# The first stage's products laid with the summed index innermost, and the scalar harmonic moved behind the sums

## Chip, cores, metric

One core of one Trainium2 chip runs the whole program in one launch. The metric is device time in microseconds (us), the median of repeated runs. Engines: PE is TensorE, DVE is VectorE, ACT is ScalarE, POOL is GpSimd, SP is SyncE.

## What is computed

Two graph layers with a layer norm ahead of each, on 3125 nodes of 32 features and 53125 edges. The change concerns the first layer. Cut to it:

```python
h = relu(edge_feat @ W1 + b1)                       # 64 per edge
w = (h @ W2 + b2).reshape(e, 4, 8, 8)               # four 8x8 matrices per edge
w_000, w_011, w_101, w_110 = w[:, 0], w[:, 1], w[:, 2], w[:, 3]
s = node[:, :8]; v = node[:, 8:].reshape(n, 8, 3)
s_e, v_e = s[src], v[src]                           # gathered by edge
sh0, sh1 = edge_sh[:, 0], edge_sh[:, 1:4]           # scalar harmonic, vector harmonic
m0 = ALPHA * (einsum('ei,eio->eo', s_e * sh0, w_000) + C110 * einsum('eim,em,eio->eo', v_e, sh1, w_110))
m1 = ALPHA * (einsum('ei,em,eio->eom', s_e, sh1, w_011) + einsum('eim,eio->eom', v_e * sh0, w_101))
out0, out1 = segment_sum(m0, dst), segment_sum(m1, dst)
```

The sum over i (8 terms) is what is laid innermost.

## The kernel before

The 53125 edges are sorted by target node and cut into 425 tiles of 125 edges, one edge per partition; five tiles are a group, so the first stage walks 85 groups. Every tile of data per group has two buffers, taken in turn by even and odd groups. All order is written by hand: five engine programs, each in its own order, joined by counting semaphores. In the formulas below n is the group's number, and "wait_ge(x, n - 1)" means that x has been counted for group n - 2.

- **POOL** (`gather`, L363 on): for each group five indirect DMAs (L373), one per tile, fetch the source nodes' rows of 32 floats into `gath`. Ahead of a group it waits for the offsets (`src_copied`) and for the last readers of the buffer two groups back: `d_read` (DVE's `factor_d`) and `factors_ready` (ACT's `factors`).
- **ACT**: `relu` of the hidden layer (L465), `factors` (L498: gathered row times sh0, into `z_av`; L500: a copy of the plain scalars into `z_sd`), `copy_src` (L456: offsets for a later gather), one-hot rows of the targets (L471, L478).
- **PE**: per step `hidden` of group n + 2 (L629), `weights` of group n + 1 (L642, five 125x256 results in PSUM), `window` of group n (L654: messages times one-hot rows, summed over the group).
- **DVE** (`messages`), per group n in this order: `sum_factor_d` of n (L882), `add_window` of n - 2 (L869), `times_sh1` of n - 1 (L916), `products` of n (L892, L894, L898, which read the weights from PSUM), `factor_d` of n + 1 (L876, the first reader of a gathered group), `sum_products` of n (L908).

`prod` holds 6 paths of 8x8 products per tile. It is written as (i, o), and L908 sums it through a view that swaps the two:

```python
vec.tensor_reduce(msg[s][:, :, 0:SUMS].rearrange("p t (c o) -> p t c o", c=PATHS),
                  prod[:, :, :, :, :].rearrange("p t c i o -> p t c o i"), AX_X, ALU.add)
```

After the 85 groups PE adds the self-interaction (L678) around the last two windows, and sums are turned (L611) and added to x. The second and third stages (L719 to L743, L1003 to L1025) walk the same edges in another way and are not touched. POOL gathers there too (L404), by offsets that ACT copies (L532).

Of the kernel before, what the change touches and what calls it, by code (L numbers as in the profile page):

```python
# [14 lines left out]
ACT = mybir.ActivationFunctionType  # L15
AX_X = mybir.AxisListType.X
# [3 lines left out]
MUL = 8  # L20
# [50 lines left out]
def gnn(nc, x_in, src_in, dst_tiles_in, dst_groups_in, ef_t_in, sh_in, w1_in, b1_in, w2_in, si0_in, si1_in,  # L71
        sage1_in, sage1_b_in, sage2_in, sage2_b_in, const_in, columns_in, out):
    ctx = ExitStack()
    with ctx:
# [18 lines left out]

        w1 = sb("w1", [128, HID0])
        b1 = sb("b1", [HID0, 1])
        w2 = sb("w2", [128, WCOLS])
        si = sb("si", [128, FEAT])
        sage1 = sb("sage1", [128, HID1])
# [35 lines left out]
        ef = [sb(f"ef{s}", [128, GEDGES]) for s in range(2)]  # L134
        hid = [sb(f"hid{s}", [128, GEDGES]) for s in range(2)]
        dprod = sb("dprod", [TILE, GROUP, 3, MUL])
        z_av = [sb(f"z_av{s}", [TILE, GROUP, FEAT]) for s in range(2)]
        z_sd = [sb(f"z_sd{s}", [TILE, GROUP, 2, MUL]) for s in range(2)]
        distance = [sb(f"distance{s}", [TILE, GROUP, WINDOW]) for s in range(2)]
        prod = sb("prod", [TILE, GROUP, PATHS, MUL, MUL])  # L140
        msg = [sb(f"msg{s}", [TILE, GROUP, ROWS]) for s in range(2)]
# [37 lines left out]
        filled = sem("filled")  # L179
        eps_ready = sem("eps_ready")  # L180
        si_zeroed = sem("si_zeroed")
        sage_filled = sem("sage_filled")
        src_step = sem("src_step")
        zeroed = sem("zeroed")
# [156 lines left out]
        @block.gpsimd  # L341
        def _(pool):
            gps = nc.gpsimd

            gps.memset(eps[:, :], EPS).then_inc(eps_ready, 1)
            gps.memset(si[:, :], 0.0).then_inc(si_zeroed, 1)
            gps.memset(ones[:, :], 1.0)
            gps.memset(w1[:, :], 0.0)
            gps.memset(ef[0][:, :], 0.0)
            gps.memset(ef[1][:, :], 0.0)  # L350
            gps.memset(sage2[:, :], 0.0)
            gps.memset(w2[:, :], 0.0).then_inc(zeroed, 1)
            gps.memset(h1_t[:, :], 0.0)
            for s in range(2):
                gps.memset(msg[s][:, :, DEG:ROWS], 1.0)
                gps.memset(hid[s][:, :], 1.0)
            gps.memset(acc[:, :], 0.0).then_inc(filled, 1)
            gps.memset(stack[:, :], 0.0)
            gps.memset(parts[:, :, ROWS:128], 0.0)
            gps.memset(row_hot[:, :, TILE:128], 0.0).then_inc(sage_filled, 1)  # L360
            n_pass = passes(pool)

            def gather(group):  # L363

                i, n, s, use, _, third = group(0)
                pool.wait_ge(src_copied, n + 1)
                if third:
                    pool.wait_ge(d_read, n - 1)
                    pool.wait_ge(factors_ready, n - 1)
                pool.wait_ge(table_in[0], 16)  # L370
                pool.nop(nofuse=True)
                for t in range(GROUP):
                    pool.indirect_dma_start(  # L373
                        out=gath[s][:, t, :], out_offset=None, in_=tables[0],
                        in_offset=bass.IndirectOffsetOnAxis(ap=src_slot[s][:, t:t + 1], axis=0),
                    ).then_inc(gathered[s], 16)

            def end(group, j):
                pool.wait_ge(added[0], (j + 1) * GROUPS)

            over_groups(pool, n_pass, nothing, gather, end)

            for ph in (1, 2):

                high, mid, low = (parts[:, :, k * FEAT:(k + 1) * FEAT] for k in range(PARTS))
                pool.wait_ge(h_ready[1] if ph == 1 else y_ready, 1)
                gps.tensor_copy(high, h[:, :, :]).then_inc(parts_step, 1)
                pool.wait_ge(parts_step, (ph - 1) * 3 + 1)
                gps.tensor_tensor(xc[:, :, :], h[:, :, :], high, ALU.subtract).then_inc(parts_step, 1)
                pool.wait_ge(parts_step, (ph - 1) * 3 + 2)  # L390
                gps.tensor_copy(mid, xc[:, :, :]).then_inc(parts_step, 1)
                pool.wait_ge(parts_step, (ph - 1) * 3 + 3)
                gps.tensor_tensor(low, xc[:, :, :], mid, ALU.subtract).then_inc(parts_ready[ph - 1], 1)

                def unit(u, n, k, last, ph=ph):

                    for s, q in enumerate(POOLED):
                        pool.wait_ge(pool_src_ready[ph - 1][s], n + 1)
                        if k:
                            pool.wait_ge(summed[ph], turn(n - 1, q))  # L400
                        pool.wait_ge(table_in[ph], 16)
                        pool.nop(nofuse=True)
                        for t in range(GROUP):
                            pool.indirect_dma_start(  # L404
                                out=pool_rows[s][:, t, :], out_offset=None, in_=tables[ph],
                                in_offset=bass.IndirectOffsetOnAxis(ap=pool_src[s][:, t:t + 1], axis=0),
                            ).then_inc(pool_in[ph - 1][s], 16)

                def end(j, n, ph=ph):
                    pool.wait_ge(added[ph], n * UNIT)  # L410

                over_units(pool, n_pass, nothing, unit, end)

        @block.scalar
        def _(act):
# [3 lines left out]
            act.wait_ge(zeroed, 1)  # L419
            act.dma_start(w1[0:FEAT, :], w1_in).then_inc(par_in, 16)  # L420
            act.dma_start(b1[:, :], b1_in).then_inc(par_in, 16)
            act.dma_start(w2[0:HID0 + 1, :], w2_in).then_inc(par_in, 16)
            act.dma_start(sage1[:, :], sage1_in).then_inc(par_in, 16)
            act.dma_start(sage1_b[:, :], sage1_b_in).then_inc(par_in, 16)
            act.dma_start(sage2[0:HID1, 0:2 * FEAT], sage2_in).then_inc(par_in, 16)
# [20 lines left out]
            std_and_table(0)  # L446
            n_pass = passes(act)
            act.wait_ge(par_in, PAR_IN)
            act.wait_ge(graph_in, GRAPH_IN)

            def copy_src(group):
# [39 lines left out]
            def factors(group):  # L491
# [3 lines left out]
                if third:  # L495
                    act.wait_ge(weights_read, n - 1)
                for t in range(GROUP):
                    nc.scalar.activation(z_av[s][:, t, :], gath[s][:, t, :], ACT.Copy,  # L498
                                         scale=sh_all[:, bass.ds(i * GROUP + t, 1), 0])
                nc.scalar.copy(z_sd[s][:, :, 0, :], gath[s][:, :, 0:MUL]).then_inc(factors_ready, 1)  # L500

            def ahead(group):

# [88 lines left out]
        def _(pe):  # L592
# [24 lines left out]
            n_pass = passes(pe)  # L617
            pe.wait_ge(par_in, PAR_IN)
            pe.wait_ge(filled, 1)
            pe.wait_ge(h_t_ready[0], 1)  # L620
            for ph in range(3):
                def hidden(group):
# [161 lines left out]
        def _(dve):  # L784
# [94 lines left out]
            def sum_factor_d(group):  # L879
                i, n, s, use, _, _ = group  # L880
                dve.wait_ge(d_read, n + 1)
                vec.tensor_reduce(z_sd[s][:, :, 1, :], dprod[:, :, :, :].rearrange("p t m i -> p t i m"), AX_X,  # L882
                                  ALU.add).then_inc(d_ready, 1)

            def products(group):
# [3 lines left out]
                dve.wait_ge(d_ready, n + 1)  # L889
                dve.wait_ge(factors_ready, n + 1)  # L890
                dve.wait_ge(weights_ready, n + 1)
                vec.tensor_tensor(prod[:, :, 0, :, :], w[:, :, 0:64].rearrange("p t (i o) -> p t i o", i=MUL),  # L892
                                  z_av[s][:, :, 0:MUL].unsqueeze(3).to_broadcast([TILE, GROUP, MUL, MUL]), ALU.mult)
                vec.tensor_tensor(  # L894
                    prod[:, :, 1:4, :, :].rearrange("p t m i o -> p t (m i) o"),
                    w[:, :, 64:128].rearrange("p t (m n) -> p t m n", m=1).to_broadcast([TILE, GROUP, 3, 64]),
                    z_av[s][:, :, MUL:FEAT].unsqueeze(3).to_broadcast([TILE, GROUP, 3 * MUL, MUL]), ALU.mult)
                vec.tensor_tensor(prod[:, :, 4:6, :, :].rearrange("p t c i o -> p t (c i) o"),  # L898
                                  w[:, :, 128:256].rearrange("p t (i o) -> p t i o", o=MUL),
                                  z_sd[s][:, :, :, :].rearrange("p t c i -> p t (c i)").unsqueeze(3)  # L900
                                  .to_broadcast([TILE, GROUP, 2 * MUL, MUL]), ALU.mult).then_inc(weights_read, 1)

            def sum_products(group):
                i, n, s, use, _, third = group
                if third:
                    dve.wait_ge(summed[0], n - 1)
                dve.wait_ge(weights_read, n + 1)
                vec.tensor_reduce(msg[s][:, :, 0:SUMS].rearrange("p t (c o) -> p t c o", c=PATHS),  # L908
                                  prod[:, :, :, :, :].rearrange("p t c i o -> p t c o i"), AX_X,
                                  ALU.add).then_inc(products_summed, 1)  # L910

            def times_sh1(group):

                i, n, s, use, _, _ = group
                dve.wait_ge(products_summed, n + 1)
                vec.tensor_tensor(msg[s][:, :, SUMS:SH_SUMS].rearrange("p t (m o) -> p t m o", m=3),  # L916
                                  msg[s][:, :, 4 * MUL:5 * MUL].unsqueeze(2).to_broadcast([TILE, GROUP, 3, MUL]),
                                  sh_all[:, bass.ds(i * GROUP, GROUP), 1:4].unsqueeze(3)
                                  .to_broadcast([TILE, GROUP, 3, MUL]), ALU.mult).then_inc(msg_ready, 1)

            def messages(group):

# [11 lines left out]
            for ph in range(3):  # L934
                sums = stack if ph == 1 else acc
                done(vec.tensor_copy(base[:, :], base0[:, 0, :]))
                if ph == 0:
# [37 lines left out]
                    for k in range(BLOCKS // TURNED):  # L975
# [2 lines left out]
                        got = psum[:TILE, k, 0:TURNED * ROWS].rearrange("p (b r) -> p b r", r=ROWS)  # L978
                        scalars = x[:, a:z, 0:MUL]
                        vectors = x[:, a:z, MUL:FEAT].rearrange("p b (o m) -> p b m o", m=3)  # L980
                        for s_row, v_row in ((0, MUL), (5 * MUL, SUMS)):
                            vec.tensor_tensor(scalars, scalars, got[:, :, s_row:s_row + MUL], ALU.add)
                            done(vec.tensor_tensor(vectors, vectors, got[:, :, v_row:v_row + 3 * MUL]
                                                   .rearrange("p b (m o) -> p b m o", m=3), ALU.add))
# [141 lines left out]
```

## Time and profile before

| what | value |
|---|---|
| median of 3 runs | 1300.75 us (1298.85 to 1302.65) |
| span of the profiled execution | 1303.3 us |
| its other time | the results give none; only its span is known |
| busy PE / DVE / ACT / POOL | 958.4 / 1003.0 / 582.2 / 962.0 us |
| first gather starts / last gather starts | 30.4 / 674.6 us |
| mean granted clock of PE | 0.858 |

Busy times are sums over all stages. The first stage lies between the first and the last gather, with a head of some 30 us ahead of it and a tail of some 19 us until its last sum (L869) is added. A group of the first stage is read from the stretch of the timeline in which its gathers, DVE's work and PE's work stand side by side.

### The profile page before, as it was taken

To read this page: it belongs to the slowest core of one execution; us is meant where nothing else is said; L and a number is where in the kernel's file an instruction comes from. 1 tells how busy PE (TensorE), PEld (TensorE's weight loads), DVE (VectorE), ACT (ScalarE), POOL (GpSimd) and SP (SyncE) were. 2 spreads that over 40 slices of the span, in tenths; PEclk is the share of its full clock that TensorE was granted. 3 is DMA by queue.
4 is the path that set the end of the run, shared out by engine and by line. 5 is a ranking of instruction groups with operands and counts; after the bars stand their busy time and mean duration, and the time that the engine had idled before them with its cause. 6 is when DMAs were issued, how large, how long until landed. Compare 5 with 4: busy or idle time off the path is not lost.

```text
span 1303.3 us, 26906 instructions
## 1 busy us (share of the span) xinstructions
PE 958.4 (74%) x7016; PEld 637.4 (49%) x7016; DVE 1003.0 (77%) x1995; ACT 582.2 (45%) x1980; POOL 962.0 (74%) x794
## 2 busy tenths in 40 slices
PE   2676767777777767777786787777777588778774
PEld 1454545545554545555465454444545255455443
DVE  6588888888888888888887968676753977777762
ACT  2444554554445455445441444444442254445441
POOL 4878787878788787878752688788782678888873
PEclk9788898888878888888875889999987698999997
DMA  2111111111111111111101111111110011111111
GB/s 95 22 21 21 23 22 21 24 21 21 21 24 21 21 24 21 21 21 24 21 12 28 32 12 11 11 11 11 11 12 4 19 13 11 11 11 11 11 11 19
DMA packets 31117, 25.48 MB, mean 20 GB/s; under 512 B 23045, under 2 KB 23488, under 8 KB 30996
## 3 DMA queue, kind: packets, MB, share of 16 engines
q0 software_dynamic: 24480, 13.13, 9.6%
q1 hardware_dynamic: 5452, 10.30, 3.0%
q10 hardware_dynamic: 1160, 1.74, 0.5%
q8 instruction: 12, 0.20, 0.1%
q14 instruction: 13, 0.11, 0.0%
HBM read 22.67 MB, written 1.61 MB: 19 GB/s over the span
## 4 chain that ended last, share of the span: by engine, by line
PE 15%; POOL 13%; issue 12%; DMA 12%; DVE 5%; ACT 1%; DVEq 1%; POOLq 0%; ACTq 0%
POOL pool_rows L404 11%; DMA pool_rows<-table,pool_src 9%; PE psum L719 6%; PE psum L743 3%; POOL gath L373 3%; DMA gath<-table,src_slot 2%; DVE column_hot L1025 2%; PE psum L730 1%; PE psum L654 1%; PE psum L629 1%; PE psum L775 1%; PE psum L678 1%; DVE row_hot L1023 1%; PE psum L611 1%; PE psum L771 1%
## 5 line engine op out<-in xcount | busy, mean ns | idle before, releaser
L373 POOL DMA_INDIRECT gath<-table,src_slot x425 | 516.1, 1214 | 146.8 <-issue 112.9
L404 POOL DMA_INDIRECT pool_rows<-table,pool_src x340 | 422.6, 1243 | 119.2 <-issue 94.5
L719 PE MATMUL psum<-column_hot,row_hot 125*128 125x432 bf16 x1530 | 315.0, 362 | 18.5 <-DVE column_hot L1025 12.3
L1025 DVE TENSOR_SCALAR column_hot<-columns,key 125x1200 bf16<-125x1200 int16 x510 | 307.6, 603 | 0.0
L908 DVE TENSOR_REDUCE msg<-prod 125x240 f32<-125x1920 f32 x85 | 306.6, 3607 | 0.1
L1023 DVE TENSOR_SCALAR row_hot<-columns,src_p 125x125 bf16<-125x125 int16 x510 | 184.9, 363 | 119.1 <-PE psum L719 118.8
L642 PE MATMUL psum<-w,hid 128*125 128x256 f32 x850 | 252.5, 453 | 1.2 <-DVE prod L898 1.2
L654 PE MATMUL psum<-hot,msg 125*96 125x48 f32 x850 | 104.4, 277 | 164.4 <-DVE msg L916 162.6
L719 PEld LDWEIGHTS psum<-column_hot,row_hot 125*128 125x128 bf16 x1530 | 152.5, 105 | 148.0 <-issue 35.7
L465 ACT ACTIVATE hid<-psum,b 64x500 f32<-64x500 f32 (+1 forms) x170 | 78.7, 511 | 314.0 <-PE psum L629 314.0
L642 PEld LDWEIGHTS psum<-w,hid 128*125 128x125 f32 x850 | 185.7, 228 | 53.7 <-issue 17.7
L654 PEld LDWEIGHTS psum<-hot,msg 125*96 125x96 f32 x850 | 93.8, 190 | 195.5 <-DVE msg L916 194.9
L471 ACT ACTIVATE distance<-const,dst_rel 125x48 f32<-125x48 f32 x765 | 189.2, 326 | 0.5
L629 PE MATMUL psum<-ef,w 128*64 128x500 f32 (+1 forms) x340 | 141.8, 554 | 3.2 <-ACT h_t L442 2.2
L552 ACT CAST counts<-psum 128x432 f16<-128x432 f32 x102 | 52.9, 519 | 158.8 <-PE psum L719 158.3
L743 PE MATMUL psum<-pool_hot,pool_rows 125*32 125x48 f32 x680 | 45.9, 220 | 95.1 <-DMA pool_rows<-table,pool_src 95.1
L498 ACT ACTIVATE z_av<-gath,sh_all 125x32 f32<-125x32 f32 x425 | 98.9, 311 | 11.5 <-DMA gath<-table,src_slot 11.0
L730 PEld LDWEIGHTS psum<-counts,parts 125*128 125x128 bf16 x2550 | 78.7, 96 | 40.8 <-DVE stack L1003 16.4
L730 PE MATMUL psum<-counts,parts 125*128 125x48 f16 x2550 | 82.0, 184 | 22.0 <-DVE stack L1003 12.1
L876 DVE TENSOR_TENSOR dprod<-gath,shc_all 125x120 f32<-125x120 f32 x85 | 24.3, 285 | 94.9 <-DMA gath<-table,src_slot 94.9
L894 DVE TENSOR_TENSOR prod<-psum,z_av 125x960 f32<-125x960 f32 x85 | 97.2, 1144 | 0.0
L629 PEld LDWEIGHTS psum<-ef,w 128*64 128x64 f32 x340 | 48.0, 163 | 77.0 <-issue 70.6
(109 smaller groups left out, 640.2 us busy)
## 6 DMA issues: line engine op xcount, KB each, us to landing
gath<-table,src_slot POOLq DMA_INDIRECT x425, 2.7
ef<-in_ef_t_dram SPq DMA_DIRECT2D x85, 78.1 KB, 2.0
pool_rows<-table,pool_src POOLq DMA_INDIRECT x340, 2.7
table<-h ACTq DMA_DIRECT2D x3, 390.6 KB
inv_deg<-inv_row SPq DMA_DIRECT2D x1, 1171.9 KB, 7.2
sh_all<-in_sh_dram SPq DMA_DIRECT2D x1, 830.1 KB
x<-in_x_dram SPq DMA_DIRECT2D x1, 390.6 KB
out_dram<-h ACTq DMA_DIRECT2D x1, 390.6 KB
```

What stands on the lines that cost most here:

```text
L373: pool.indirect_dma_start(out=gath[s][:, t, :], out_offset=None, in_=tables[0], in_offset=bass.IndirectOffsetOnAxis(ap=src_slot[s][:, t:t ...
L404: pool.indirect_dma_start(out=pool_rows[s][:, t, :], out_offset=None, in_=tables[ph], in_offset=bass.IndirectOffsetOnAxis(ap=pool_src[s][: ...
L471: last = nc.scalar.activation(to[:, t, :], iota[:TILE, :], ACT.Abs, bias=dst_rel[:, bass.ds(i * GROUP + t, 1)])
L498: nc.scalar.activation(z_av[s][:, t, :], gath[s][:, t, :], ACT.Copy, scale=sh_all[:, bass.ds(i * GROUP + t, 1), 0])
L629: last = nc.tensor.matmul(ps, w1[:, :], ef[s][:, a:z], start=True, stop=True)
L642: last = nc.tensor.matmul(weights_ps[s][:, t, :], hid[s][:, t * TILE:(t + 1) * TILE], w2[:, :], start=True, stop=True)
L654: last = nc.tensor.matmul(window_ps, msg[s][:, t, :], hot[s][:, t, :], start=(t == 0), stop=(t == GROUP - 1))
L719: last = nc.tensor.matmul(counts_ps[c][:, i, 0:z - a], row_hot[:, e, :], column_hot[:, e, a:z], start=(t == 0), stop=(t == GROUP - 1))
L730: last = nc.tensor.matmul(counted_ps, parts[:, b, :], counts[c][:TILE, b * WINDOW:(b + 1) * WINDOW], start=(b == 0), stop=(b == BLOCKS - 1))
L908: vec.tensor_reduce(msg[s][:, :, 0:SUMS].rearrange("p t (c o) -> p t c o", c=PATHS), prod[:, :, :, :, :].rearrange("p t c i o -> p t c o i ...
L1023: vec.tensor_scalar(row_hot[:, e, 0:TILE], columns[:TILE, 0:TILE], src_p[:, bass.ds(tile, 1)], None, ALU.is_equal)
L1025: vec.tensor_scalar(column_hot[:, e, :], columns[:TILE, :], key[:, bass.ds(tile, 1)], None, ALU.is_equal).then_inc(edges_hot[ph - 1], 1)
```

## The change

The weights W2 are loaded into a tile of their own, and two ACT copies write them into `w2` with i innermost and with the matrices in the order 000, 011, 101, 110, so that PE's 256 columns come out that way. The products are written with i innermost, three instructions of 640, 320 and 960 elements per partition where there were 320, 960 and 640. The first reads the gathered scalars as they lie in `gath`, not scaled by sh0; so L500's copy is gone, `factors` scales only the 24 vector features (`z_v`), and a new multiply scales the 8 sums of path 000 by sh0. Because `products` now reads `gath`, the gather also waits for `weights_read`.

```diff
+        w2_in_sb = sb("w2_in_sb", [HID0 + 1, WCOLS])
-        z_av = [sb(f"z_av{s}", [TILE, GROUP, FEAT]) for s in range(2)]
-        z_sd = [sb(f"z_sd{s}", [TILE, GROUP, 2, MUL]) for s in range(2)]
+        z_v = [sb(f"z_v{s}", [TILE, GROUP, 3 * MUL]) for s in range(2)]
+        z_d = [sb(f"z_d{s}", [TILE, GROUP, MUL]) for s in range(2)]
...
                     pool.wait_ge(factors_ready, n - 1)
+                    pool.wait_ge(weights_read, n - 1)
...
-            act.dma_start(w2[0:HID0 + 1, :], w2_in).then_inc(par_in, 16)
+            act.dma_start(w2_in_sb[:, :], w2_in).then_inc(par_in, 16)
...
             act.wait_ge(par_in, PAR_IN)
+            for pair in range(2):
+                last = nc.scalar.copy(
+                    w2[0:HID0 + 1, pair * 128:(pair + 1) * 128].rearrange("p (c o i) -> p c o i", c=2, i=MUL),
+                    w2_in_sb[:, :].rearrange("p (k c i o) -> p k c o i", k=2, c=2, i=MUL)[:, :, pair, :, :])
+            last.then_inc(w2_ready, 1)
...
-                    nc.scalar.activation(z_av[s][:, t, :], gath[s][:, t, :], ACT.Copy,
-                                         scale=sh_all[:, bass.ds(i * GROUP + t, 1), 0])
-                nc.scalar.copy(z_sd[s][:, :, 0, :], gath[s][:, :, 0:MUL]).then_inc(factors_ready, 1)
+                    last = nc.scalar.activation(z_v[s][:, t, :], gath[s][:, t, MUL:FEAT], ACT.Copy,
+                                                scale=sh_all[:, bass.ds(i * GROUP + t, 1), 0])
+                last.then_inc(factors_ready, 1)
...
             pe.wait_ge(filled, 1)
+            pe.wait_ge(w2_ready, 1)
...
+                vec.tensor_tensor(prod[:, :, 0:2, :, :].rearrange("p t c o i -> p t (c o) i"),
+                                  w[:, :, 0:128].rearrange("p t (o i) -> p t o i", i=MUL),
+                                  spread_o(gath[s][:, :, 0:MUL], 2), ALU.mult)
+                vec.tensor_tensor(prod[:, :, 2:3, :, :].rearrange("p t c o i -> p t (c o) i"),
+                                  w[:, :, 192:256].rearrange("p t (o i) -> p t o i", i=MUL),
+                                  spread_o(z_d[s][:, :, :], 1), ALU.mult)
...
+                    prod[:, :, 3:6, :, :].rearrange("p t m o i -> p t (m o i)"),
+                    w[:, :, 128:192].rearrange("p t (m n) -> p t m n", m=1).to_broadcast([TILE, GROUP, 3, 64]),
+                    spread_o(z_v[s][:, :, :].rearrange("p t (m i) -> p (t m) i", m=3), 1),
+                    ALU.mult).then_inc(weights_read, 1)
...
-                                  prod[:, :, :, :, :].rearrange("p t c i o -> p t c o i"), AX_X,
-                                  ALU.add).then_inc(products_summed, 1)
+                                  prod[:, :, :, :, :], AX_X, ALU.add).then_inc(products_summed, 1)
...
-                                  .to_broadcast([TILE, GROUP, 3, MUL]), ALU.mult).then_inc(msg_ready, 1)
+                                  .to_broadcast([TILE, GROUP, 3, MUL]), ALU.mult)
+                vec.tensor_tensor(msg[s][:, :, 0:MUL], msg[s][:, :, 0:MUL],
+                                  sh_all[:, bass.ds(i * GROUP, GROUP), 0:1].to_broadcast([TILE, GROUP, MUL]),
+                                  ALU.mult).then_inc(msg_ready, 1)
```

POOL's loop over the groups, an odd group and part of the next turn, before; each row of five DMAs is shown as one and four:

```order
L368 REGISTER_ALU [waits src_copied]
L373 DMA gath<-table,src_slot 125x32 [waits table_in0,d_read,factors_ready]
L373 DMA gath<-table,src_slot 125x32 x4
L366 REGISTER_ALU
L373 DMA gath<-table,src_slot 125x32 [waits table_in0,factors_ready,src_copied,d_read]
L373 DMA gath<-table,src_slot 125x32 x4
```

The same place now:

```order
L370 REGISTER_ALU [waits src_copied]
L376 DMA gath<-table,src_slot 125x32 [waits table_in0,weights_read,d_read,factors_ready]
L376 DMA gath<-table,src_slot 125x32 x4
L368 REGISTER_ALU
L376 DMA gath<-table,src_slot 125x32 [waits weights_read,table_in0,factors_ready,src_copied,d_read]
L376 DMA gath<-table,src_slot 125x32 x4
```

Nothing moved there; the first gather of each group waits for one semaphore more, `weights_read`, which the last product of the group two back counts.

DVE's loop over the groups, one group from its first reduce to its sum of products, before (`z_sd` and `dprod` belong to `factor_d`, `acc` to the window):

```order
L869 ISA [waits summed0]
L869 TENSOR_TENSOR acc<-acc,psum 96x48
L916 ISA [waits products_summed]
L916 TENSOR_TENSOR msg<-msg,sh_all 125x5x24
L892 TENSOR_TENSOR prod<-psum,z_av 125x5x64 [waits weights_ready,factors_ready,d_ready]
L894 TENSOR_TENSOR prod<-psum,z_av 125x5x192
L898 TENSOR_TENSOR prod<-psum,z_sd 125x5x128
```

The same place now:

```order
L879 ISA [waits summed0]
L879 TENSOR_TENSOR acc<-acc,psum 96x48
L930 ISA [waits products_summed]
L930 TENSOR_TENSOR msg<-msg,sh_all 125x5x24
L934 ISA
L934 TENSOR_TENSOR msg<-msg,sh_all 125x5x8
L906 TENSOR_TENSOR prod<-psum,gath 125x5x128 [waits weights_ready,factors_ready,d_ready]
L909 TENSOR_TENSOR prod<-psum,z_d 125x5x64
L912 TENSOR_TENSOR prod<-psum,z_v 125x5x192
```

One multiply of 5x8 elements stands new between `times_sh1` and the products, and the products stand in another order of size.

## Rows read from the trace of the kernel before

**Rows 1.** The page's busy times: busy us (share of the span) xinstructions.

```profile
PE 958.4 (74%) x7016; PEld 637.4 (49%) x7016; DVE 1003.0 (77%) x1995; ACT 582.2 (45%) x1980; POOL 962.0 (74%) x794
```

**Rows 2.** POOL's gather line: duration ns, then its idle time, releaser, us, times.

```profile
L373 POOL DMA_INDIRECT gath<-table,src_slot x425: 1206/1212/1368, 30.4 to 674.6; - x142
...
  issue: 112.9, 370
```

**Rows 3.** Timeline of one group, POOL and DVE: start us, us, engine, line.

```profile
311.36 1.21 POOL L373 DMA_INDIRECT gath<-table,src_slot  x1 [0.30 <-issue]
...
312.74 0.28 DVE L876 TENSOR_TENSOR dprod<-gath,shc_all 125x120 f32<-125x120 f32 x1 [1.21 <-DMA gath<-table,src_slot]
...
312.94 3.60 DVE L908 TENSOR_REDUCE msg<-prod 125x240 f32<-125x1920 f32 x1
...
315.92 1.21 POOL L373 DMA_INDIRECT gath<-table,src_slot  x1 [0.30 <-issue]
...
316.65 0.20 DVE L869 TENSOR_TENSOR acc<-acc,psum 96x48 f32 x1
316.76 0.28 DVE L916 TENSOR_TENSOR msg<-msg,sh_all 125x120 f32<-125x120 f32 x1
316.95 0.49 DVE L892 TENSOR_TENSOR prod<-psum,z_av 125x320 f32<-125x320 f32 x1
...
318.42 0.82 DVE L898 TENSOR_TENSOR prod<-psum,z_sd 125x640 f32<-125x640 f32 x1
...
318.96 1.21 POOL L373 DMA_INDIRECT gath<-table,src_slot  x1 [0.31 <-issue]
```

**Rows 4.** Groups of instructions by line: busy us, mean ns of one, idle.

```profile
L908 DVE TENSOR_REDUCE msg<-prod 125x240 f32<-125x1920 f32 x85 | 306.6, 3607 | 0.1
L894 DVE TENSOR_TENSOR prod<-psum,z_av 125x960 f32<-125x960 f32 x85 | 97.2, 1144 | 0.0
L892 DVE TENSOR_TENSOR prod<-psum,z_av 125x320 f32<-125x320 f32 x85 | 40.9, 482 | 6.4 <-PE psum L642 5.2 <-ACT z_sd L500 0.8
L478 ACT ACTIVATE hot<-distance 125x240 f32<-125x240 f32 x85 | 34.2, 403 | 5.4
L882 DVE TENSOR_REDUCE z_sd<-dprod 125x40 f32<-125x120 f32 x85 | 23.6, 278 | 0.0
L500 ACT COPY z_sd<-gath 125x40 f32<-125x40 f32 x85 | 18.0, 212 | 0.0
L442 ACT COPY h_t<-psum 32x500 f32<-32x500 f32 (+1 forms) x7 | 6.1, 1130 | 3.3 <-PE psum L602 3.3
L806 DVE TENSOR_REDUCE stat<-x 125x25 f32<-125x800 f32 x2 | 2.0, 977 | 0.0
```

**Rows 5.** Timeline of the third stage's first gather and what released it.

```profile
1016.11 0.20 ACT L532 COPY pool_src<-src_all 125x5 uint32<-125x5 uint32 x1 [17.93 <-DVE base_row L851]
...
1017.21 1.24 POOL L404 DMA_INDIRECT pool_rows<-table,pool_src  x1 [1.18 <-ACT pool_src L532]
```

**Rows 6.** DVE's waits in the first stage: us in total, times, longest.

```profile
DVE dprod L876 <- DMA gath<-table,src_slot: 94.9, 85, 7.3
...
DVE prod L892 <- PE psum L642: 5.2, 13, 0.8
```

**Rows 7.** Timeline of the first stage's start.

```profile
29.00 0.37 ACT L456 COPY src_slot<-src_all 125x5 uint32<-125x5 uint32 x2
...
30.36 1.37 POOL L373 DMA_INDIRECT gath<-table,src_slot  x1 [17.50 <-ACT src_slot L456]
```

**Rows 8.** Timeline of the first stage's end, PE and DVE.

```profile
674.41 1.05 PE L654 MATMUL psum<-hot,msg 125*96 125x48 f32 x10
...
677.62 7.67 PE L678 MATMUL psum<-si,h_t 32*125 32x32 f32 x32
...
687.71 0.28 DVE L916 TENSOR_TENSOR msg<-msg,sh_all 125x120 f32<-125x120 f32 x1
...
691.32 1.83 PE L654 MATMUL psum<-hot,msg 125*96 125x48 f32 x10
```

More of the change, by code:

```diff
@@ L181, in gnn @@
         si_zeroed = sem("si_zeroed")
+        w2_ready = sem("w2_ready")
         sage_filled = sem("sage_filled")
@@ L881, in sum_factor_d @@
                 dve.wait_ge(d_read, n + 1)
-                vec.tensor_reduce(z_sd[s][:, :, 1, :], dprod[:, :, :, :].rearrange("p t m i -> p t i m"), AX_X,
+                vec.tensor_reduce(z_d[s][:, :, :], dprod[:, :, :, :].rearrange("p t m i -> p t i m"), AX_X,
                                   ALU.add).then_inc(d_ready, 1)
@@ L891, in products, with spread_o @@
                 dve.wait_ge(weights_ready, n + 1)
-                vec.tensor_tensor(prod[:, :, 0, :, :], w[:, :, 0:64].rearrange("p t (i o) -> p t i o", i=MUL),
-                                  z_av[s][:, :, 0:MUL].unsqueeze(3).to_broadcast([TILE, GROUP, MUL, MUL]), ALU.mult)
-                vec.tensor_tensor(
[L895 to L901, printed above, removed]
+                def spread_o(z, n):
+                    return z.unsqueeze(2).to_broadcast([TILE, z.shape[1], n * MUL, MUL])
+                vec.tensor_tensor(prod[:, :, 0:2, :, :].rearrange("p t c o i -> p t (c o) i"),
[4 more added lines that the diff above has]
+                                  spread_o(z_d[s][:, :, :], 1), ALU.mult)
+                vec.tensor_tensor(
+                    prod[:, :, 3:6, :, :].rearrange("p t m o i -> p t (m o i)"),
+                    w[:, :, 128:192].rearrange("p t (m n) -> p t m n", m=1).to_broadcast([TILE, GROUP, 3, 64]),
+                    spread_o(z_v[s][:, :, :].rearrange("p t (m i) -> p (t m) i", m=3), 1),
+                    ALU.mult).then_inc(weights_read, 1)
             def sum_products(group):
@@ L916, in times_sh1 @@
                 vec.tensor_tensor(msg[s][:, :, SUMS:SH_SUMS].rearrange("p t (m o) -> p t m o", m=3),
-                                  msg[s][:, :, 4 * MUL:5 * MUL].unsqueeze(2).to_broadcast([TILE, GROUP, 3, MUL]),
+                                  msg[s][:, :, MUL:2 * MUL].unsqueeze(2).to_broadcast([TILE, GROUP, 3, MUL]),
                                   sh_all[:, bass.ds(i * GROUP, GROUP), 1:4].unsqueeze(3)
-                                  .to_broadcast([TILE, GROUP, 3, MUL]), ALU.mult).then_inc(msg_ready, 1)
+                                  .to_broadcast([TILE, GROUP, 3, MUL]), ALU.mult)
+                vec.tensor_tensor(msg[s][:, :, 0:MUL], msg[s][:, :, 0:MUL],
+                                  sh_all[:, bass.ds(i * GROUP, GROUP), 0:1].to_broadcast([TILE, GROUP, MUL]),
+                                  ALU.mult).then_inc(msg_ready, 1)
             def messages(group):
@@ L980, in _ @@
                         vectors = x[:, a:z, MUL:FEAT].rearrange("p b (o m) -> p b m o", m=3)
-                        for s_row, v_row in ((0, MUL), (5 * MUL, SUMS)):
+                        for s_row, v_row in ((0, 3 * MUL), (2 * MUL, SUMS)):
                             vec.tensor_tensor(scalars, scalars, got[:, :, s_row:s_row + MUL], ALU.add)
```

## Prediction

> **What bounds the kernel now.** I read the page's busy times first, then POOL's gather line, then one group on the timeline, then the waits, and last the start and the end of the first stage.
>
> The busy times [rows 1] suggest DVE: 1003.0 us, the longest of all, with POOL at 962.0. But these are sums over three stages, so the stage that is changed has to be looked at alone. There the gather line decides [rows 2]: 425 gathers, the median 1212 ns, the longest 1368, and between them idle time put down to "issue", 112.9 us in 370 gaps, which is 0.30 us each. A gather every 1.21 + 0.30 = 1.515 us, five to a group: 7.58 us. On the timeline [rows 3] the first gather of one group starts at 311.36 and the first of the next at 318.96: 7.60 us. 425 x 1.515 is 644 us, and the first and the last gather start 644.2 us apart [rows 2]. So POOL issues without a break from the first group to the last, and it sets the pace. DVE's side says the same: before each of 85 `factor_d` (L876) it sits idle until the gathered rows land, 94.9 us in all [rows 6].
>
> So an engine that is busier over the whole run is still not the bound of this stage, and what DVE saves there only makes it wait longer for the gather, unless something ties POOL back to DVE. The change adds just such a tie.
>
> **The sum over i (L908).** It takes 3607 ns for 1920 elements [rows 4], 1.80 ns an element after a start of 0.15 us (that start from L894 and L892: 1144 ns for 960 elements and 482 for 320 give 1.034 ns an element, and leave 151 ns). L806, which sums runs that lie together, takes 977 ns for 800 elements. From it 1120 elements more at 1.034 ns make 2135 to 2150 ns; I take **2.15 us**. The lower bound is that rate itself, since no row of this size beats it. The upper bound is 3.61, no change: L882 sums 120 elements through a swapped view too and takes 278 ns, which is the full rate (151 + 124), so a swapped view alone does not prove the cost. What L908 has besides is eight far elements per sum instead of three. I take the lower end because L806 is nearest in length and layout. Saved: 3.61 - 2.15 = 1.46 us a group.
>
> The Trainium skill bears on this ("Vector Engine (DVE) Microarchitecture Reference", measured stream behaviour on trn2): a source that hops with every element costs 1.73 ns a column, one that comes in runs of adjacent words 1.054. By its figures the sum would be about 2.1 us, an estimate from that page. L908's 1.80 agrees with the rule, L882's 278 ns does not show it.
>
> **The products.** Still 640, 320 and 960 elements from PSUM, at the same rate: 0. A run of eight read again in place of one element read eight times could only matter if the rate changed, and L806 reads runs at full rate.
>
> **The new multiply by sh0.** 40 elements per group on DVE. The neighbours L869 and L916 start 0.11 us apart [rows 3], so it costs **0.11 us** a group between the sum and the products; the upper bound is the whole of a small instruction, 0.20 [rows 3]. It also holds `msg_ready`, and with it PE's window and what PE does next, back by as much; this is inside the 1.46 saved ahead of it.
>
> **ACT's copy (L500).** Gone, 212 ns a group, and five factors of 24 instead of 32. ACT was late for the products in 0.8 us of 85 groups [rows 4]: 0.
>
> **The new wait of the gather.** The gather of group n + 2 may now start only when the products of group n have been read from its buffer. Behind it on POOL stand all later gathers, and everyone waits for those, so a delay here is never made up. How late would it be? Two numbers are needed. First, the lead that a gather needs after its releaser: the offsets of the third stage's first gather were copied by 1016.11 + 0.20 = 1016.31, and it started at 1017.21 [rows 5], **0.90 us** later, though POOL had nothing else to do. Second, when the products end: the group whose rows have landed at 312.74 has its products done at 318.42 + 0.82 = 319.24 [rows 3]; the gather begun at 311.36 is that of the next group, and that of the group after it starts at 318.96. With DVE as it is, the wait would end at 320.14, 1.18 us late. With the faster sum and the added multiply, products end at 319.24 - 1.46 + 0.11 = 317.89, and the wait ends at 318.79: in time, but by **0.17 us** only.
>
> That is an ordinary group. In 13 of the 85 the products also waited for PE's weights, 5.2 us in all [rows 6], 0.40 each. PE runs from a message to the weights that follow it without regard to POOL, so this wait remains. In those groups the new wait is late by 0.40 - 0.17 = 0.23 us: 13 x 0.23 = **3.0 us**. Bounds: nothing, if the lead of 0.90 is shorter for an engine that is working on the gather before; 53 us if the sum gains nothing (below).
>
> **The head.** Two ACT copies of 65x128 stand ahead of the first `copy_src`. The first offsets are copied at 29.00 and the first gather follows at 30.36 [rows 7], with ACT as its releaser, so they shift everything. L500 (40 elements, 212 ns) and L478 (240, 403) [rows 4] give 0.955 ns an element: 0.30 us for 128, **0.6 us** for two. With the slow rate of L442's scattered view (500 elements, 1130) it would be 0.4 each; starts that overlap by 0.1 would bring the two to 0.4.
>
> **The tail.** When the gathers are over, PE is the chain. The window of the third last group starts at 674.41 on its message, and from there PE goes on: weights, self-interaction (677.62, 7.67 us), window, self-interaction, and the last window at 691.32 [rows 8]. The last message is there at 687.71 + 0.28, 3.3 us early, so the last two sums' saving is hidden; only the one ahead of 674.41 counts: 1.46 - 0.11 = **1.35 us** less.
>
> Sum: + 0.6 + 3.0 - 1.35 = +2.25 us. On the profiled execution's span of 1303.3 that is 1305.5. That span is 2.55 above the median of the runs, 1300.75, and the sum laid on the median gives **1303.0 us**. A change under 0.3%, 3.9 us, can't be told from none in this kernel. The later stages run the same instructions and are counted at 0.
>
> **Rivals.**
> 1. *Forecast: the wait is late in the slow groups only, or in none.* +2.25; without any lateness -0.75, so 1300.0 to 1303.0. For it: the margin of 0.17. Chance 0.55 (0.40 with some lateness, 0.15 with none).
> 2. *The wait is late in every group* (slower). Since the lateness of one group passes to the gather two on, an excess d in every group costs 83 / 2 = 41 x d. It decides when the sum takes more than 2.15 + 0.17 = 2.32 us, or the lead more than 1.07. With the sum at 2.5 us: 0.18 x 41 = 7.4, and the slow groups up to 5.2 more: 12.6 + 0.6 - 1.35 = +11.9, 1312.6. With the sum unchanged: (1.18 + 0.11) x 41 = 53, 1353. For it: so thin a margin made of three numbers. Against: 2.15 and 0.11 come from plain rows. Chance 0.36.
> 3. *DVE's gain counts in full*: 85 x 1.35 = 115 us, 1186. Against it is the unbroken row of gathers [rows 2]. Chance 0.02.
> 4. *The added multiply holds POOL up.* It has two inputs in SBUF. If each of 85 stopped POOL for its 0.19 us, that is 16 us: 1316. Against: L916, which has two such inputs, runs at 316.76 inside the gather that started at 315.92, and that gather takes 1.21 like its neighbours [rows 3]. Chance 0.04. The Trainium skill has this rule ("SBUF — State Buffer", who interferes with whom): a DVE instruction with two SBUF inputs contends with a GpSimd instruction that reads SBUF. The trace shows nothing of it here.
>
> Another gain that I don't see has 0.03.
>
> **Chances and range.** Faster by over 0.3%: rival 3 and the unseen, 0.05. Within: 0.55. Slower: rivals 2 and 4, 0.40. The range begins a little under the case without lateness, 1298.5, and ends at 1311, short of the sum at 2.5 us; about 0.07 lies under it and 0.13 over it. The forecast's own range is 1299 to 1304.6.
>
> **What would show it.** The sum at 2.1 to 2.2 us, the products' three instructions at the old rates, and DVE's idle time ahead of `factor_d` grown from 1.1 to some 2.4 us a group, about 210 us in all, show the first steps right. For the wait: the gaps between gathers stay 0.30, save for some 13 that are longer by a few tenths, put down to the last product; the span from the first to the last gather grows from 644.2 to 647 us. If it grows by more than 6, the wait is late in ordinary groups, and the place to look is the sum's length and the distance from the products' end to the gather's start. The first gather should start at about 31.0. I am wrong most likely in the margin of 0.17 us: it is the difference of times forty times its size.

## The result, and the profile after

The changed kernel takes 1308.35 us (median of 16 runs, 1304.53 to 1312.74) against 1302.57 of before (16 runs): a ratio of 1.0047, 95% interval 1.0035 to 1.0059. In a second set of runs, on another chip, it was 1.0055 (1.0036 to 1.0073). It is slower by about 6 us; 2.25 were forecast.

The page's busy times after, which answer to [rows 1]:

```profile
PE 963.6 (74%) x7016; PEld 636.4 (49%) x7016; DVE 886.7 (68%) x2080; ACT 573.1 (44%) x1897; POOL 959.4 (73%) x794
```

DVE is busy for 116 us less, and the kernel is slower. The groups of instructions by line say where the 116 us went (busy us, mean ns of one, idle before); they answer to [rows 4]:

```profile
L923 DVE TENSOR_REDUCE msg<-prod 125x240 f32<-125x1920 f32 x85 | 182.3, 2144 | 0.1
L912 DVE TENSOR_TENSOR prod<-psum,z_v 125x960 f32<-125x960 f32 x85 | 97.2, 1143 | 0.0
L906 DVE TENSOR_TENSOR prod<-psum,gath 125x640 f32<-125x640 f32 x85 | 69.3, 815 | 6.7 <-PE psum L652 6.0 <-ACT z_v L507 0.6
L909 DVE TENSOR_TENSOR prod<-psum,z_d 125x320 f32<-125x320 f32 x85 | 40.5, 476 | 0.0
L886 DVE TENSOR_TENSOR dprod<-gath,shc_all 125x120 f32<-125x120 f32 x85 | 24.7, 291 | 213.6 <-DMA gath<-table,src_slot 213.6
L934 DVE TENSOR_TENSOR msg<-msg,sh_all 125x40 f32<-125x40 f32 x85 | 16.0, 188 | 0.0
```

The sum over i fell from 3607 to 2144 ns, the products stayed what they were, and DVE now waits 213.6 us for gathers where it waited 94.9 [rows 6]. What was saved has become waiting. POOL's gather line, and its idle time, which answer to [rows 2]:

```profile
L376 POOL DMA_INDIRECT gath<-table,src_slot x425: 1205/1209/1365, 30.8 to 681.4; - x142
...
  issue: 132.1, 408
```

First to last gather is 650.6 us instead of 644.2, although a gather itself takes no longer (median 1209 ns). The gaps have grown. One of them, on the timeline of an odd group (start us, us, engine, line), with an earlier round of PE's weights for comparison:

```profile
159.90 2.42 PE L652 MATMUL psum<-w,hid 128*125 128x256 f32 x10
...
169.51 3.41 PE L652 MATMUL psum<-w,hid 128*125 128x256 f32 x10
...
173.06 0.82 DVE L906 TENSOR_TENSOR prod<-psum,gath 125x640 f32<-125x640 f32 x1 [0.25 <-PE psum L652]
...
174.20 1.15 DVE L912 TENSOR_TENSOR prod<-psum,z_v 125x960 f32<-125x960 f32 x1
174.62 1.21 POOL L376 DMA_INDIRECT gath<-table,src_slot  x1 [0.30 <-issue]
...
176.39 1.21 POOL L376 DMA_INDIRECT gath<-table,src_slot  x1 [0.56 <-issue]
```

PE's weights (L652) take 3.41 us where they took 2.42 ten microseconds earlier; the products wait 0.25 for them, end at 174.20 + 1.15 = 175.35, and the gather of the group two on starts 1.04 us after that, in a gap of 0.56 instead of 0.30. The word "issue" hides the cause: the releaser is a semaphore of DVE that the view doesn't name. Why PE was slow shows in the granted clock of stretches (us, busy of PE, PEld, DVE, ACT, POOL, then PE's clock, DMA share, GB/s):

```profile
165.00:169.50 4.50, 4.03 (x14) 2.43 (x14) 2.62 (x7) 0.23 (x1) 3.52 (x4) 0.50 0.11 11
169.50:173.00 3.50, 3.50 (x13) 2.64 (x12) 2.95 (x6) 3.26 (x14) 2.69 (x3) 0.71 0.19 33
173.00:176.00 3.00, 3.00 (x18) 2.11 (x19) 2.29 (x3) 1.16 (x3) 2.42 (x2) 1.00 0.10 11
```

The clock was at its lower level, 0.50 or 1.2 GHz, ahead of the late products, with PE busy for 4.03 of 4.50 us; the weights at 159.90 had run at 1.00. The other kind of late group has no wait of PE in it, an even one:

```profile
195.91 0.19 DVE L934 TENSOR_TENSOR msg<-msg,sh_all 125x40 f32<-125x40 f32 x1
196.02 0.81 DVE L906 TENSOR_TENSOR prod<-psum,gath 125x640 f32<-125x640 f32 x1
...
197.15 1.14 DVE L912 TENSOR_TENSOR prod<-psum,z_v 125x960 f32<-125x960 f32 x1
197.64 1.21 POOL L376 DMA_INDIRECT gath<-table,src_slot  x1 [0.30 <-issue]
199.25 1.21 POOL L376 DMA_INDIRECT gath<-table,src_slot  x1 [0.40 <-issue]
```

Products end at 198.29, the gather starts 0.96 later, 0.1 late. Taking each of the 83 groups that can wait in this way: 40 gathers start more than 0.04 us late, 7.7 us together. All 19 that follow products with a wait for PE are among them (5.7 us). Of the 41 other even groups 17 are late, 1.4 us together, and of the 23 other odd ones 4, 0.6 us together.

The late products keep a beat that the sums hide. From group 13 to group 81 they are those of every fourth group, 18 times in a row. The gathers that they delay start at 145.70, 176.39, 207.09 and 237.77, 30.7 us apart, and PE's clock is at its lower level at the same distance (columns as above):

```profile
134.10:140.70 6.60, 5.91 (x19) 3.91 (x20) 4.39 (x10) 2.10 (x9) 5.14 (x5) 0.50 0.15 23
164.80:171.40 6.60, 5.92 (x19) 3.93 (x20) 4.35 (x10) 2.10 (x8) 5.19 (x5) 0.50 0.15 23
195.50:202.10 6.60, 5.95 (x19) 3.95 (x20) 4.41 (x9) 2.12 (x8) 5.16 (x5) 0.50 0.15 23
226.30:232.90 6.60, 6.10 (x19) 4.11 (x20) 4.48 (x9) 2.17 (x9) 5.03 (x5) 0.50 0.15 23
```

In the kernel before there is no such beat: 13 groups waited for PE, 4 to 13 groups apart, and four groups take 30.3 to 30.5 us.

The whole difference of the two profiled spans, +4.6 us, by stage: first gather 30.81 instead of 30.36 [rows 7], +0.45; first to last gather +6.4; last gather to last added window -1.35 (below); all later stages -0.9, in which nothing was changed (one execution each). The last two rows of PE and DVE answer to [rows 8]:

```profile
680.82 2.39 PE L652 MATMUL psum<-w,hid 128*125 128x256 f32 x10
681.43 1.21 POOL L376 DMA_INDIRECT gath<-table,src_slot  x1 [0.30 <-issue]
...
698.81 0.20 DVE L879 TENSOR_TENSOR acc<-acc,psum 96x48 f32 x1 [5.59 <-PE psum L664]
```

From 681.43 to 698.81 are 17.38 us. Before they were 18.73, from the last gather to the same window:

```profile
674.55 1.21 POOL L373 DMA_INDIRECT gath<-table,src_slot  x1 [0.30 <-issue]
...
693.28 0.20 DVE L869 TENSOR_TENSOR acc<-acc,psum 96x48 f32 x1 [5.30 <-PE psum L654]
```

### The profile page after: what moved, and what is told of

It reads as the page before. It is cut to its first block, busy times and chain, and to the rows that moved or that the text cites. A ratio compares the mean times of both kernels' runs of the same rounds, so it can differ in the third digit from the quotient of the medians.

```text
span 1307.9 us, 27031 instructions
## 1 busy us (share of the span) xinstructions
PE 963.6 (74%) x7016; PEld 636.4 (49%) x7016; DVE 886.7 (68%) x2080; ACT 573.1 (44%) x1897; POOL 959.4 (73%) x794
## 4 chain that ended last, share of the span: by engine, by line
POOL 30%; issue 25%; DMA 19%; PE 13%; DVE 9%; DVEq 3%; ACT 1%; POOLq 0%; ACTq 0%; SPq 0%
POOL gath L376 18%; POOL pool_rows L407 12%; DMA gath<-table,src_slot 9%; DMA pool_rows<-table,pool_src 9%; PE psum L729 5%; PE psum L753 2%; DVEq L874 2%; DVE column_hot L1042 2%; PE psum L740 1%; PE psum L785 1%; PE psum L688 1%; DVE msg L923 1%; DVE row_hot L1040 1%; DVE z_d L892 1%; DMA const<-in_const_dram 1%
## 5 line engine op out<-in xcount | busy, mean ns | idle before, releaser
L376 POOL DMA_INDIRECT gath<-table,src_slot x425 | 514.8, 1211 | 154.6 <-issue 132.1
L652 PE MATMUL psum<-w,hid 128*125 128x256 f32 x850 | 245.9, 444 | 0.7 <-DVE prod L912 0.7
L664 PE MATMUL psum<-hot,msg 125*96 125x48 f32 x850 | 107.2, 282 | 166.2 <-DVE msg L934 164.9
L652 PEld LDWEIGHTS psum<-w,hid 128*125 128x125 f32 x850 | 181.4, 224 | 51.4 <-issue 17.1
L923 DVE TENSOR_REDUCE msg<-prod 125x240 f32<-125x1920 f32 x85 | 182.3, 2144 | 0.1
L886 DVE TENSOR_TENSOR dprod<-gath,shc_all 125x120 f32<-125x120 f32 x85 | 24.7, 291 | 213.6 <-DMA gath<-table,src_slot 213.6
L639 PE MATMUL psum<-ef,w 128*64 128x500 f32 (+1 forms) x340 | 149.8, 580 | 5.0 <-ACT w L454 4.0
L507 ACT ACTIVATE z_v<-gath,sh_all 125x24 f32<-125x24 f32 x425 | 96.2, 302 | 85.6 <-DMA gath<-table,src_slot 85.6
L740 PE MATMUL psum<-counts,parts 125*128 125x48 f16 x2550 | 81.8, 184 | 22.7 <-DVE stack L1020 11.4
L912 DVE TENSOR_TENSOR prod<-psum,z_v 125x960 f32<-125x960 f32 x85 | 97.2, 1143 | 0.0
```

Of the source, the lines that this page charges most:

```text
L376: pool.indirect_dma_start(out=gath[s][:, t, :], out_offset=None, in_=tables[0], in_offset=bass.IndirectOffsetOnAxis(ap=src_slot[s][:, t:t ...
L639: last = nc.tensor.matmul(ps, w1[:, :], ef[s][:, a:z], start=True, stop=True)
L652: last = nc.tensor.matmul(weights_ps[s][:, t, :], hid[s][:, t * TILE:(t + 1) * TILE], w2[:, :], start=True, stop=True)
L664: last = nc.tensor.matmul(window_ps, msg[s][:, t, :], hot[s][:, t, :], start=(t == 0), stop=(t == GROUP - 1))
L740: last = nc.tensor.matmul(counted_ps, parts[:, b, :], counts[c][:TILE, b * WINDOW:(b + 1) * WINDOW], start=(b == 0), stop=(b == BLOCKS - 1))
L912: vec.tensor_tensor(prod[:, :, 3:6, :, :].rearrange("p t m o i -> p t (m o i)"), w[:, :, 128:192].rearrange("p t (m n) -> p t m n", m=1).t ...
```

## Experiments

Theory A: the gather's new wait is the whole loss. Theory B: the new layout, the added multiply or the reading of gathered rows costs the time. Within A it was then asked what sizes the lateness. Ratios are to the kernel before on the same chip.

**1. The tie taken away, by a copy.**

```diff
-                    pool.wait_ge(weights_read, n - 1)
...
+                nc.scalar.copy(z_s[s][:, :, :], gath[s][:, :, 0:MUL]).then_inc(factors_ready, 1)
...
-                                  spread_o(gath[s][:, :, 0:MUL], 2), ALU.mult)
+                                  spread_o(z_s[s][:, :, :], 2), ALU.mult)
```

> The changed kernel, but the scalars for the first product are copied by ACT into a tile of their own as before, unscaled, and the gather does not wait for the products. Theory A (the gather's new wait is the whole loss): the gaps between gathers are 0.30 us again, first to last gather about 644 us instead of 650.6, and what is left is the later start (+0.45) and the shorter tail (-1.35): about 0.9 us faster than before, some 1301.7. Rival B (the layout, the added multiply or the weights' copies cost the time): it stays near 1308, 5 to 6 us slower than before.

Measured: ratio 1.0011 (0.9998 to 1.0024). The gather line:

```profile
L376 POOL DMA_INDIRECT gath<-table,src_slot x425: 1206/1212/1368, 30.9 to 675.6; - x142
```

First to last gather 644.7 us, no gap longer than usual, and DVE's sum still 2144 ns. So A: the layout alone costs nothing there. The 0.9 us of gain did not come. In the profiled execution PE's last weights fell on a stretch with a granted clock of 0.61,

```profile
674.79 3.76 PE L652 MATMUL psum<-w,hid 128*125 128x256 f32 x10
```

3.76 us where the changed kernel had 2.39 at 1.00, and the tail was 18.5 us, not 17.4. What the other executions lost is not known.

**2. The tie alone.**

```diff
                     pool.wait_ge(factors_ready, n - 1)
+                    pool.wait_ge(weights_read, n - 1)
```

> The kernel before with the gather's wait for the products and nothing else of the change. Theory A: products end at 319.24 in the group shown, a gather follows its releaser by 0.94 to 1.04 us, and it started at 318.96: 1.2 to 1.3 us late in every group, passed on to every second group, so 41 x 1.25 = 51 us, and up to 5 more from groups in which PE is late: 1354 to 1360. First to last gather about 695 to 700 us. Rival B (a wait costs only what the changed kernel shows, since POOL looks ahead): under 10 us, below 1313.

Measured: 1359.85 us, ratio 1.0459 (1.0444 to 1.0475). Gather line and timeline:

```profile
L374 POOL DMA_INDIRECT gath<-table,src_slot x425: 1205/1209/1367, 30.2 to 732.4; - x142
```

```profile
317.52 0.82 DVE L899 TENSOR_TENSOR prod<-psum,z_sd 125x640 f32<-125x640 f32 x1
319.38 1.21 POOL L374 DMA_INDIRECT gath<-table,src_slot  x1 [1.50 <-issue]
```

The wait by itself costs 58 us in the first stage (702.2 against 644.2), a little over the 41 times 1.25 and the slow groups that were expected. All 41 odd groups are late, by 1.29 us each, and the even ones by 6 us together: the prediction's rule that a lateness passes to the gather two on holds. That the shorter sum pays most of this back in the changed kernel follows from the two numbers, 58 here and 6.4 there.

**3. The tie kept, but counted by the first product.**

```diff
-                    pool.wait_ge(weights_read, n - 1)
+                    pool.wait_ge(scalars_read, n - 1)
...
-                                  spread_o(gath[s][:, :, 0:MUL], 2), ALU.mult)
+                                  spread_o(gath[s][:, :, 0:MUL], 2), ALU.mult).then_inc(scalars_read, 1)
```

> The changed kernel, but the gather waits for a count that the first product alone gives, the only one that reads the gathered scalars; it ends 1.46 us ahead of the last product. Theory A: the wait is over at least 0.9 us before the gather is due, also where PE is late; gaps 0.30 us, first to last gather 644 us, total about 0.9 us faster than before, some 1301.7. Rival B (reading the gathered rows in the product costs the time): it stays near 1308 although the own copy does not.

Measured: ratio 1.0001 (0.9990 to 1.0011), which lies clear of the changed kernel's 1.0035 to 1.0059. First to last gather 644.4 us, no late gap:

```profile
L377 POOL DMA_INDIRECT gath<-table,src_slot x425: 1206/1212/1376, 30.9 to 675.2; - x142
```

Reading the gathered rows costs nothing, and B falls in its last form: the loss is the moment at which the buffer is given back.

**4. Fewer waits on the gather.**

```diff
-                    pool.wait_ge(d_read, n - 1)
-                    pool.wait_ge(factors_ready, n - 1)
                     pool.wait_ge(weights_read, n - 1)
```

> The changed kernel without the gather's two waits for factor_d and for the factors, which the wait for the products implies. Theory C (the lead from releaser to gather grows by some 0.05 us with each wait that POOL still has to look at: 0.90 where two stand, 0.94 in even groups, 1.04 in odd ones with five): the lead falls to 0.90 to 0.95 in both, the lateness of 7.7 us in all falls by 2 to 4, total 2 to 4 us slower than before. Rival D (the lead is fixed, the odd groups differ for another reason): the lead stays 0.94 and 1.04, total 5 to 6 us slower than before.

Measured: ratio 1.0049 (1.0031 to 1.0067), first to last gather 648.1 us, lateness 5.1 us. An odd and an even group:

```profile
159.25 1.15 DVE L910 TENSOR_TENSOR prod<-psum,z_v 125x960 f32<-125x960 f32 x1
161.25 1.21 POOL L374 DMA_INDIRECT gath<-table,src_slot  x1 [0.85 <-issue]
```

```profile
74.52 1.15 DVE L910 TENSOR_TENSOR prod<-psum,z_v 125x960 f32<-125x960 f32 x1
...
76.56 1.21 POOL L374 DMA_INDIRECT gath<-table,src_slot  x1 [0.50 <-issue]
```

Leads of 0.85 and 0.89, a little under what theory C gave: the lead does depend on the other waits, and rival D is out. In time the kernel is not told from the changed one.

**5. Two more waits.**

```diff
                     pool.wait_ge(weights_read, n - 1)
+                    pool.wait_ge(d_ready, n - 1)
+                    pool.wait_ge(weights_ready, n - 1)
```

> The changed kernel with two more waits on the gather, for counts that the products' count implies; by the program's order they stand ahead of the wait for the products in the queue, with as many waits behind it as in the changed kernel. Theory C1 (the lead grows with the number of waits, 0.05 each): leads of 1.04 and 1.13, lateness about 11 us, total 9 us slower than before. Theory C2 (it grows with the waits that stand behind the late one: none 0.86, one 0.90, two 0.94, four 1.04): leads stay 0.94 and 1.04, lateness 7 to 8 us, 5 to 6 slower than before.

Measured: leads 0.94 and 1.03, lateness 8.5 us, first to last gather 651.4 us; the leads bear out C2. The time, ratio 1.0072 (1.0043 to 1.0100) in 4 runs, has its middle at the 9 us of C1, and its interval reaches down to the 5 to 6 of C2: it can't decide.

**6. The late wait last.**

```diff
-                    pool.wait_ge(weights_read, n - 1)
                 pool.wait_ge(table_in[0], 16)
                 pool.nop(nofuse=True)
+                if third:
+                    pool.wait_ge(weights_read, n - 1)
+                    pool.nop(nofuse=True)
```

> The changed kernel with all its waits of the gather kept, but the one for the products put behind the others, with an empty instruction of its own. Theory C2 (what counts is how many waits stand behind the late one): lead 0.86 to 0.90 in even and odd groups, lateness 3.7 to 4.7 us instead of 7.7, first to last gather 647 to 648.5 us, 3 us less than the changed kernel on the same chip. Rival (the number of waits counts, or the group's parity): leads stay 0.94 and 1.04, no difference from the changed kernel.

> The changed kernel itself, for the comparison on the same chip: leads 0.94 and 1.04, lateness 7 to 8 us, 5 to 6 us slower than before.

Measured: ratios 1.0055 (1.0034 to 1.0076) for the late wait last and 1.0055 (1.0036 to 1.0073) for the changed kernel. The lead is 0.87 in odd and even groups alike, as an odd and an even one show:

```profile
143.47 1.15 DVE L914 TENSOR_TENSOR prod<-psum,z_v 125x960 f32<-125x960 f32 x1
...
145.50 1.21 POOL L378 DMA_INDIRECT gath<-table,src_slot  x1 [0.70 <-issue]
```

```profile
197.56 1.15 DVE L914 TENSOR_TENSOR prod<-psum,z_v 125x960 f32<-125x960 f32 x1
199.58 1.21 POOL L378 DMA_INDIRECT gath<-table,src_slot  x1 [0.89 <-DVE prod L914]
```

So C2 is right about the lead, and the expectation was wrong about its worth: lateness was 6.8 us against 7.2, first to last gather 649.8 against 650.3. In this execution the products waited 9.1 us for PE, against 5.4 in the changed kernel beside it. So a shorter lead alone did not shorten the time. What it would be worth with the same waits for PE these runs don't show.

**7. The multiply by sh0 done twice.**

```diff
+                vec.tensor_tensor(z_twice[:, :, :], msg[s][:, :, 0:MUL],
+                                  sh_all[:, bass.ds(i * GROUP, GROUP), 0:1].to_broadcast([TILE, GROUP, MUL]),
+                                  ALU.mult)
```

> The changed kernel with one more multiply of the size of the added one in each group, written to a spare tile. Theory A: products end 0.11 us later in every group; walking the changed kernel's 83 groups with leads of 0.94 and 1.04 and this shift gives a lateness of 11.4 us instead of 7.7, so first to last gather about 654.4 us and 9 to 10 us slower than before. Rival (the lateness comes from slow groups alone, ordinary groups have room for 0.11): 13 slow groups by 0.11, 1.4 us more than the changed kernel.

Measured: lateness 9.9 us in 47 groups, first to last gather 652.7 us; ratio 1.0043 (1.0027 to 1.0059). The profile goes A's way, by more than half of the amount (9.9 against 7.7, where 11.4 was expected): 27 of the 34 odd groups without a wait for PE are now late, so ordinary groups had no room for 0.11 us. The time does not follow: A's 9 to 10 us lie outside the interval (3.5 to 7.7 us), and no loss against the changed kernel is seen. Here too the waits for PE were others, 4.2 us in 13 groups instead of 6.0 in 19.

**8. DVE's saving without the tie.**

```diff
-                                  prod[:, :, :, :, :].rearrange("p t c i o -> p t c o i"), AX_X,
+                                  prod[:, :, :, :, :], AX_X,
```

> The kernel before, in which L908 sums eight neighbours of the old layout, so over o and not over i: the sums are wrong ones, everything else is the same, and no wait is added. Theory A (POOL sets the pace): L908 takes 2.15 us instead of 3.61, DVE's busy time falls by 124 us, DVE waits that much longer for gathers, first to last gather stays 644 us, total 1.3 to 1.5 us faster by the tail alone. Rival (DVE's work counts in part): tens of us faster, up to 1180.

This kernel sums over o, so its results are not those of the program; the amount of work is the same. Measured: ratio 0.9999 (0.9979 to 1.0019). The page's busy times and `factor_d`:

```profile
PE 951.1 (73%) x7016; PEld 631.1 (49%) x7016; DVE 879.4 (68%) x1995; ACT 586.0 (45%) x1980; POOL 959.8 (74%) x794
```

```profile
L876 DVE TENSOR_TENSOR dprod<-gath,shc_all 125x120 f32<-125x120 f32 x85 | 24.8, 292 | 217.1 <-DMA gath<-table,src_slot 217.1
```

DVE does 124 us less and waits 122 us more for gathers; first to last gather 644.0 us. The forecast gain of 1.3 to 1.5 us lies inside the interval and is not shown by the time, but the tail is 17.1 us instead of 18.7. From the first to the last gather none of the 124 us shortens the stage.

**9. Own count, and W2 laid by POOL.** As experiment 3, with

```diff
+            pool.wait_ge(par_in, PAR_IN)
+            for pair in range(2):
+                last = gps.tensor_copy(
```

in place of ACT's two copies.

> The changed kernel with the gather waiting for the first product's own count, and with W2 laid by two copies on POOL, which is idle there, instead of ACT. Theory A: gaps of 0.30 us, first to last gather 644 us, the first gather at 30.3 to 30.4 instead of 30.8 to 30.9, the tail as in the changed kernel if PE's clock is the same there: 1.0 to 1.5 us faster than before, 0.5 faster than the own count alone. Rival (POOL's copies delay its own start, or the first gather does not hang on ACT): no gain over the own count.

Measured: 1299.90 us, ratio 0.9993 (0.9970 to 1.0016). The first gather starts at 30.49 instead of 30.89 in experiment 3, so its start did hang on ACT's copies, and first to last gather is 642.8 us. It has the lowest ratio of the versions with the new layout, but the intervals overlap: that it beats experiment 3 or the kernel before isn't shown.

## Why the prediction was right and where it failed

- **What bounds the stage**: right. POOL issues gathers without a break, and DVE's saving turned into waiting (experiment 8). The rival that DVE counts in full is out.
- **The sum over i**: taken as 2.15 us, measured 2.144. The estimate of about 2.1 worked out from the Trainium skill ("Vector Engine (DVE) Microarchitecture Reference", measured stream behaviour on trn2) agrees.
- **The products** at 0 and **the added multiply** at 0.11 us: right; products begin 0.11 us after the multiply does (195.91 and 196.02 in the group shown above).
- **The head**: 0.6 forecast, 0.45 measured; experiment 9 takes 0.4 of it back.
- **The tail**: -1.35 forecast, 17.38 - 18.73 = -1.35 measured. The gain can also be lost to PE's clock, as in experiment 1, so hitting it to the hundredth is partly luck.
- **GpSimd held up by the multiply's two inputs**: not seen, the 425 gathers take 514.8 us together where they took 516.1.
- **The new wait of the gather**: the mechanism is right, the size is not. This is the term that failed: 3.0 us forecast, 7.7 us of lateness measured and +6.4 us from first to last gather (gathers and other gaps were 1.3 us shorter). With the measured terms the sum is 0.45 + 6.4 - 1.35 = +5.5, against +5.8 between the medians.

Three things were too small in that term. First, the lead: 0.90 us was read where one wait stood behind the late one; here, by the order of POOL's queue in the trace, two stand behind it in even groups (0.94) and four in odd ones (1.04). (Of POOL's two rows of waits listed under the change, the one with five names on its gather is the odd group, the one with four the even.) The slow groups are nearly all odd, 18 of 19, so their margin was 0.03 and not 0.17; 0.316 us of waiting for PE each, less 0.03, gives 0.29, and they were 0.30 late. Second, their number: 19 groups waited for PE and not 13, for 6.0 us and not 5.2. Third, a margin of 0.17 taken from one group was counted as safe for all the ordinary ones; 17 even ones and 4 odd ones were a little late, 2.0 us together. In the late even ones the time from the start of the last gather to `factor_d` is 3.05 us at the median, against 2.98 in the even ones in time. How much of the 5 us missed belongs to the first, I cannot say: experiment 6 shortened the lead without shortening the time.

A reading that would fit this, and that no run tests: in the changed kernel a late gather moves PE's work too, and the late products and the clock's low stretches come at one distance, 30.7 us for four groups. If that distance sets the pace, a little more or less of lead or work in a group changes where the lateness falls and hardly its sum.

The time of 1308.35 lies within the stated range of 1298.5 to 1311, but 1.8 us of its distance from 1303.0 is the base: 16 runs put the kernel before at 1302.57, where 3 had put it at 1300.75. The likeliest case, a change within 0.3%, did not come, and the measured +0.47% lies on the side to which 0.40 was given. But rival 2 as it was put is not what happened either: the sum stayed under 2.32 us and the lead under 1.07, the two points from which it was to decide. Its sign for lateness in ordinary groups, a growth of more than 6 us, did come with 6.4: 2.0 of the 7.7 us are theirs. The last sentence of the prediction named the place.

Open: from the start of a group's last gather to `factor_d` is 2.96 us at the median where it was 2.84 before, though the transfers' own time to landing is 2.7 in both. It is 2.90 in experiment 8 too, which has no tie. DVE is idle at that point in both kernels; I did not try what moves it. Also open is whether the number of groups in which PE is late depends on the change; it was between 11 and 19 over all the profiled executions.

## What to carry to other kernels

An engine with the longest busy time need not bound the stage: look for the engine whose gaps are all equal, here POOL with 0.30 us between gathers. When an instruction newly reads a buffer directly, the buffer comes back only when that instruction is done, so count the release at the end of the instruction that reads it and not at the last instruction of its group (experiment 3 costs nothing and gives all the loss back). A margin of a few tenths of a microsecond in a loop of 85 rounds is to be checked over all rounds, the slow ones above all, and not on one.

## Not expected of the hardware

- The time from DVE's last product to the start of a waiting indirect gather depends on how many waits stand behind the late one in POOL's queue: 0.86 to 0.87 us with none, 0.89 to 0.90 with one, 0.94 with two, 1.04 with four; waits ahead of it add nothing (two more ahead: 0.94 and 1.03).
- Of two sums through a swapped view, L908 with eight far elements per sum ran at 1.80 ns an element, and L882 with three took 278 ns for 120, the rate of a plain multiply. The swapped view was the cost in the first: read straight, it took 2145 ns (experiment 8).
